# A two-layer kernel: the recurrence's table as scaled copies on ScalarE, a reordered prologue, silu taken directly, one scale operation fewer per tile

## What was changed

- The table is no longer made on GpSimd. `table_piece` makes its two terms in ScalarE copies of 64 columns with a scale for each partition, 64 copies in all: 16 ahead of the loop, and eight in each of six tiles of the loop. VectorE adds the two terms, once for each group.
- Prologue: on VectorE `quantise(0)` stands ahead of the angles, `quantise(1)` ahead of the unit circle, and `quantise(2)` ahead of w_down's rounding. TensorE's transposes and ScalarE's copies are reordered to suit, the second tile's gate and up product and the recurrence's first product stand ahead of the loop.
- ScalarE evaluates `Silu` in place of `Tanh`, so the operations on VectorE that multiply by (1 + tanh) fall away, for each tile and each group.
- For each tile one operation on the scales is left out: the reciprocal is taken from the scaled maximum, and a constant factor goes into w_down's copy.

The diff, without the renaming of a semaphore (`z0_read` to `g0_ready`) in three waits of TensorE:

```diff
@@ -662,9 +662,8 @@
             pool.tensor_copy(coarse[:, :, :], ang[:, 2:4, NF:NA]).then_inc(pool_step, 1)
             steps[0] += 5
             pool.wait_ge(pool_step, steps[0])
-            pool.tensor_tensor(fine[:, 0, :], fine[:, 0, :], one[:, 0:NF], ALU.add).then_inc(pool_step, 1)
-            pool.tensor_tensor(fine[:, 1, :], fine[:, 1, :], two[:, 0:NF], ALU.subtract).then_inc(pool_step, 1)
-            steps[0] += 2
+            pool.tensor_tensor(fine[:, 0, :], fine[:, 0, :], one[:, 0:NF], ALU.add).then_inc(fine_ready, 1)
+            pool.tensor_tensor(fine[:, 1, :], fine[:, 1, :], two[:, 0:NF], ALU.subtract).then_inc(fine_ready, 1)
 
             nr, ni = c(26), c(27)
             pool.wait_ge(act_step, 1)
@@ -684,23 +683,6 @@
             link(pool.tensor_scalar(bc_in[:, 1, :], bc_in[:, 1, :], c(30), None, ALU.mult))
             link(pool.tensor_scalar(bc_in[:, 0, :], bc_in[:, 0, :], c(29), None, ALU.mult))
             pool.tensor_tensor(bc_in[:, 0, :], bc_in[:, 0, :], bc_in[:, 1, :], ALU.add).then_inc(bc_ready, 1)
-
-            def table_of(g):
-
-                part = lambda y: y[:, g * GN:(g + 1) * GN]
-                n = NC // G
-                t3, s3 = (part(y).rearrange("p (a j) -> p a j", j=NF) for y in (table, table2))
-                f, co = ([y[:, i, :] for i in range(2)] for y in (fine, coarse[:, :, n * g:n * g + n]))
-                pool.tensor_tensor(t3, f[0].unsqueeze(1).broadcast_to([P, n, NF]), co[0].unsqueeze(2).broadcast_to([P, n, NF]),
-                                   ALU.mult).then_inc(pool_step, 1)
-                pool.tensor_tensor(s3, f[1].unsqueeze(1).broadcast_to([P, n, NF]), co[1].unsqueeze(2).broadcast_to([P, n, NF]),
-                                   ALU.mult).then_inc(pool_step, 1)
-                steps[0] += 2
-                pool.wait_ge(pool_step, steps[0])
-                pool.tensor_tensor(part(table), part(table), part(table2), ALU.add).then_inc(table_ready, 1)
-
-            for g in range(G):
-                table_of(g)
 
             blocks = lambda y: y.rearrange("p (k c) -> p k c", c=BL)
             spread = lambda y: y.unsqueeze(2).broadcast_to([P, I // BL, BL])
@@ -898,19 +880,20 @@
 
 
 
+            quantise(0)
+
             cos_at, sin_at, cs, sn = (ang[:, i, :] for i in range(4))
             dve.wait_ge(turns_ready, 1)
             link(dve.tensor_scalar(cos_at, sin_at, PI / 2, None, ALU.add))
             link(dve.tensor_scalar(cs, cos_at, PI, -2 * PI, ALU.is_gt, ALU.mult))
             link(dve.tensor_tensor(cos_at, cos_at, cs, ALU.add))
             dve.tensor_scalar(ang[:, 0:2, :], ang[:, 0:2, :], 3.1415925, -3.1415925, ALU.min, ALU.max).then_inc(angle_ready, 1)
-
             link(dve.tensor_tensor(c(28), c(0), c(0), ALU.mult))
             link(dve.tensor_tensor(c(25), c(1), c(1), ALU.mult))
             link(dve.tensor_tensor(c(28), c(28), c(25), ALU.add))
             dve.reciprocal(c(28), c(28)).then_inc(norm2_ready, 1)
 
-            quantise(0)
+            quantise(1)
 
             dve.wait_ge(angle_ready, 1)
             dve.wait_ge(sin_ready, 1)
@@ -921,7 +904,7 @@
             link(dve.tensor_tensor(cs, cs, cos_at, ALU.mult))
             dve.tensor_tensor(sn, sn, cos_at, ALU.mult).then_inc(unit_ready, 1)
 
-            quantise(1)
+            quantise(2)
 
             dve.wait_ge(w0_in, 16 * N_W0)
             dve.tensor_tensor(nwc[:, 1:2], nwc[:, 0:1], nwc[:, 1:2], ALU.mult).then_inc(dn_ready, 1)
@@ -940,7 +923,6 @@
             link(dve.tensor_tensor(wd_v, wd_v, wd_m, ALU.subtract))
             dve.tensor_tensor(wd_blocks(wd[:, :]), wd_blocks(wd_v), wd_over(wd_amax), ALU.mult).then_inc(wq_ready, 1)
 
-            quantise(2)
             quantise(3)
 
             def parts(k, g, src):
@@ -978,12 +960,9 @@
                 tl = slice(g * TG, (g + 1) * TG)
                 flat = lambda y: y[:, tl, :].rearrange("p t d -> p (t d)")
                 dve.wait_ge(g0_ready, g + 1)
-                dve.scalar_tensor_tensor(out=flat(tmp), in0=flat(tmp), scalar=1.0, in1=bank[6 + g % 2][:, :],
-                                         op0=ALU.add, op1=ALU.mult).then_inc(z0_read, 1)
-                dve.wait_ge(z0_read, g + 1)
                 dve.wait_ge(ssm_dve, 4 * g + 4)
                 link(dve.tensor_tensor(flat(tmp), flat(tmp), flat(up), ALU.mult))
-                link(dve.scalar_tensor_tensor(out=flat(x), in0=flat(tmp), scalar=0.5, in1=flat(x), op0=ALU.mult, op1=ALU.add))
+                link(dve.tensor_tensor(flat(x), flat(tmp), flat(x), ALU.add))
                 neg_mean(g, G + g)
 
             for t in range(T):
@@ -993,27 +972,24 @@
 
 
                 hm_t = ham[:, t % 3, :]
-                gated = count(dve.scalar_tensor_tensor(out=hb[:, b, :], in0=sg[:, b, :], scalar=1.0, in1=bank[2 * b][:, 0:I],
-                                                      op0=ALU.add, op1=ALU.mult))
+                hidden = count(dve.tensor_tensor(hb[:, b, :], sg[:, b, :], bank[2 * b + 1][:, 0:I], ALU.mult))
                 if t >= 1:
                     masked = exponents(t - 1)
-                dve.wait_ge(dve_step, gated)
-                hidden = count(dve.tensor_tensor(hb[:, b, :], hb[:, b, :], bank[2 * b + 1][:, 0:I], ALU.mult))
-                if t >= 1:
-                    magic_numbers(t - 1, masked)
                 dve.wait_ge(dve_step, hidden)
                 if t >= 3:
                     dve.wait_ge(hq_ready, t - 2)
                 dve.tensor_reduce(hm_t, hb[:, b, :].rearrange("p (k c) -> p k c", c=BL), X, ALU.max,
                                   apply_absolute_value=True).then_inc(h_ready, 1)
+                if t >= 1:
+                    magic_numbers(t - 1, masked)
                 dve.wait_ge(h_ready, t + 1)
-                shrunk = count(dve.tensor_scalar(hrs[:, b, :], hm_t, 1.0 / 6.0 / TIE, 2e-12 / TIE, ALU.mult, ALU.max))
-                dve.tensor_scalar(hm_t, hm_t, 1.0 / 6.0, 2e-12, ALU.mult, ALU.max).then_inc(hscale_ready, 1)
-                dve.wait_ge(dve_step, shrunk)
-                dve.reciprocal(hrs[:, b, :], hrs[:, b, :]).then_inc(hscale_ready, 1)
+                dve.tensor_scalar(hm_t, hm_t, 1.0 / 6.0 / TIE, 1e-12 / TIE, ALU.mult, ALU.max).then_inc(hscale_ready, 1)
+                dve.wait_ge(hscale_ready, 2 * t + 1)
+                dve.reciprocal(hrs[:, b, :], hm_t).then_inc(hscale_ready, 1)
 
                 if k == 0:
-                    dve.wait_ge(table_ready, g + 1)
+                    dve.wait_ge(table_ready, 2 * NC // G * (g + 1))
+                    link(dve.tensor_tensor(table[:, cols], table[:, cols], table2[:, cols], ALU.add))
                     dve.wait_ge(ssm_pe, 3 * g + 1)
                     dve.tensor_tensor(wz[:, :], table[:, cols], bank[5][:, :], ALU.mult).then_inc(ssm_dve, 1)
                 elif k == 1:
@@ -1268,56 +1244,66 @@
             for t in range(T):
                 act.activation(xn[:, t, :], x[:, t, :], ACT.Identity, scale=st[:, 4, t:t + 1],
                                bias=st[:, 11, t:t + 1]).then_inc(xn_ready, 1)
+            def rows_u(g):
+                for t in range(g * TG, (g + 1) * TG):
+                    act.activation(up[:, t, :], x[:, t, :], ACT.Identity, scale=st[:, 12, t:t + 1],
+                                   bias=st[:, 13, t:t + 1]).then_inc(u_ready, 1)
+
+            def columns_u(g):
+                act.wait_ge(u_tr, TG * (g + 1))
+                act.copy(xt[:, g * GN:(g + 1) * GN], bank[(2, 3, 6, 7)[g]][:, :]).then_inc(xt_copied, 1)
+
+            def columns_xq(g):
+                act.wait_ge(xq_tr, TG * (g + 1))
+                act.copy(xqt[:, g * GN:(g + 1) * GN], bank[(4, 5, 4, 4)[g]][:, :]).then_inc(xqt_copied, 1)
+
+            def hidden_silu(t):
+                b = t % 2
+                act.wait_ge(gu_done, t + 1)
+                if t >= 2:
+                    act.wait_ge(h_ready, t - 1)
+                act.activation(sg[:, b, :], bank[2 * b][:, 0:I], ACT.Silu).then_inc(sg_ready, 1)
+
+            def table_piece(g, half):
+
+                n = NC // G // 2
+                for m in range((2 * g + half) * n, (2 * g + half + 1) * n):
+                    for i, y in enumerate((table, table2)):
+                        act.wait_ge(fine_ready, 2)
+                        act.activation(y[:, m * NF:(m + 1) * NF], fine[:, i, :], ACT.Copy, scale=coarse[:, i, m:m + 1]).then_inc(table_ready, 1)
+
+            rows_u(0)
+            for k in range(2):
+                act.wait_ge(wgu_tr, NW // 2 * (k + 1))
+                act.copy(wt[:, k * I:(k + 1) * I], bank[k][:, 0:I]).then_inc(wt_copied, 1)
+            rows_u(1)
+            columns_u(0)
             act.wait_ge(angle_ready, 1)
             act.activation(ang[:, 2:4, :], ang[:, 0:2, :], ACT.Sin).then_inc(sin_ready, 1)
             act.wait_ge(rho_ones, 1)
             act.wait_ge(act_step, 1)
             act.mul(rho[:, :], rho[:, :], par[:, 6:7]).then_inc(rho_ready, 1)
-
-            def rows_u(g):
```

(113 more changed lines are left out.)

## What the kernel has to compute

```python
x  = hidden_states                       # 1 x 2048 x 128
xn = layernorm(x)
# s: diagonal complex recurrence, 32 states
u  = xn * rsqrt(mean(xn * xn) + 1e-6) * norm_weight
Lam_bar = exp(Lam * exp(log_step))       # complex
Bu = u @ B_bar.T                         # B_bar from Lam_bar, Lam, B
xs = scan(state = Lam_bar * state + Bu)  # along the tokens
s  = xn + 2 * (re(xs) @ C_re.T - im(xs) @ C_im.T) + D * u
# ffn: operands rounded to fp4 in blocks of 16, with one scale for each block
fp4  = lambda v: grid(v / scale) * scale # scale = max(max|v| / 6, 1e-12)
gate, up = fp4(xn) @ fp4(w_gate).T, fp4(xn) @ fp4(w_up).T    # 352 columns
h    = silu(gate) * up
x    = x + s * silu(fp4(h) @ fp4(w_down).T)
# layer 1: 16-head causal attention, and a top-1 mixture of 8 experts
```

## The kernel as it stood

| what | before |
|---|---|
| time, median of 3 runs | 659.32 us (659.31 to 662.4) |
| time of the profiled execution | 660.77 us |
| its span in the profile | 658.8 us |
| busy in the span: TensorE / VectorE / ScalarE / GpSimd | 533.9 / 531.2 / 410.1 / 269.5 us |
| prologue: start to the first VectorE operation of the loop | 66.7 us |
| loop and last residual, to the start of layer 1's attention | about 67 to 171 us |

### Its profile

One profiled execution on the slowest core, in us unless ns is written; L12 is line 12 of the kernel. 1 busy time (PEld: TensorE's weight loads), 2 busy tenths in 40 slices (PEclk: granted clock), 3 DMA queues, 4 the chain that ended last, 5 costly groups with the idle time before them and its releaser, 6 DMA issues.

```text
span 658.8 us, 13344 instructions
## 1 busy us (share of the span) xinstructions
PE 533.9 (81%) x4678; PEld 254.5 (39%) x4678; DVE 531.2 (81%) x859; ACT 410.1 (62%) x889; POOL 269.5 (41%) x356
## 2 busy tenths in 40 slices
PE   0050787777898798889899999999999999999895
PEld 0030464455663443323434444443443433433232
DVE  4699799997967998998999998999999899931015
ACT  5561223437135076776577877677777777699994
POOL 1759387681005630000124536345344344430570
PEclk9985888887968999999899999999999999999999
DMA  5400000003221242000412323223222213210112
GB/s 137 129 1 0 0 1 1 0 12 116 91 63 59 71 117 52 17 16 2 130 43 60 86 58 86 54 68 80 61 51 74 71 50 82 64 45 5 33 38 64
DMA packets 33325, 36.07 MB, mean 55 GB/s; under 512 B 6808, under 2 KB 25752, under 8 KB 33256
## 3 DMA queue, kind: packets, MB, share of 16 engines
q1 hardware_dynamic: 26174, 19.04, 10.2%
q0 software_dynamic: 6176, 15.72, 9.7%
q10 hardware_dynamic: 912, 0.46, 0.2%
HBM read 26.75 MB, written 8.45 MB: 53 GB/s over the span
## 4 chain that ended last, share of the span: by engine, by line
PE 41%; DVE 35%; ACT 12%; issue 7%; POOL 3%; DMA 1%; SPq 1%; DVEq 0%; ACTq 0%; POOLq 0%
DVE pmax L1139 14%; PE psum L1676 12%; ACT pt L1432 9%; PE psum L1635 6%; PE psum L1659 6%; PE psum L1754 3%; PE psum L1759 2%; PE psum L1654 2%; PE psum L1630 2%; DVE mlp_mem L970 1%; ACT tmp L1254 1%; DVE mlp_mem L974 1%; PE psum L1624 1%; DVE ham L1007 1%; DVE pmax L1136 1%
## 5 line engine op out<-in xcount | busy, mean ns | idle before, releaser
L1432 ACT ACTIVATE pt<-psum 128x512 f32<-128x512 f32 (+2 forms) x576 | 290.8, 597 | 98.0 <-PE psum L1659 95.3
L1139 DVE TENSOR_REDUCE pmax<-psum 128x2 f32<-128x1024 f32 (+1 forms) x256 | 291.7, 1186 | 24.1 <-PE psum L1635 22.6
L1676 PE MATMUL psum<-pt,v 128*9 128x512 f32 (+3 forms) x1280 | 146.7, 533 | 0.0
L1659 PE MATMUL psum<-qa_mem,ka_mem 59*128 59x512 bf16 (+3 forms) x640 | 106.4, 351 | 10.8 <-ACT pt L1432 8.1
L1635 PE MATMUL psum<-ka_mem,qa_mem 56*128 56x512 bf16 (+3 forms) x640 | 106.1, 350 | 7.1 <-DVE pmax L1139 4.8
L757 POOL DMA_INDIRECT mlp_mem<-in_L_ffn_W,widx x46 | 44.9, 975 | 75.7 <-DVE wgu_mem L1189 67.8
L764 POOL TENSOR_TENSOR mlp_mem<-xt 128x512 f32<-128x512 f32 x23 | 29.3, 1272 | 84.8 <-ACT xt L1415 84.7
L1659 PEld LDWEIGHTS psum<-qa_mem,ka_mem 59*128 59x128 bf16 x640 | 33.4, 95 | 63.2 <-ACT pt L1432 31.1
L1635 PEld LDWEIGHTS psum<-ka_mem,qa_mem 56*128 56x128 bf16 x640 | 33.7, 94 | 57.5 <-DVE pmax L1139 26.7
L773 POOL CAST nparts<-nmax 128x16 bf16<-128x16 f32 x16 | 4.1, 256 | 112.8 <-DVE nmax L1146 112.8
L1477 PE MATMUL psum<-consts,tmp 128*128 128x128 f32 x16 | 4.4, 433 | 55.4 <-DVE tmp L868 55.4
(11 more groups left out here) (280 smaller groups left out, 837.7 us busy)
## 6 DMA issues: line engine op xcount, KB each, us to landing
qk_scratch<-xqt SPq DMA_DIRECT2D x8, 384.0 KB, 2.5
ka_mem<-qk_scratch SPq DMA_DIRECT2D x16, 192.0 KB
qa_mem<-qk_scratch SPq DMA_DIRECT2D x64, 48.0 KB
moe_in<-zero SPq DMA_DIRECT2D x23, 64.0 KB, 1.6
wgu_mem<-moe_in SPq DMA_DIRECT2D x23, 64.0 KB
moe_out<-wgu_mem SPq DMA_DIRECT2D x23, 64.0 KB, 1.5
x<-in_L_attn_hidden_states SPq DMA_DIRECT2D x4, 256.0 KB, 5.5
out_dram<-x SPq DMA_DIRECT2D x4, 256.0 KB, 2.3
```

Of the source, the lines that this page charges most:

```text
L1139: dve.tensor_reduce(pmax[:, u % 2, TG * jj + i:n:2 * TG, cc:cc + 1], pair[:, :, 0:w], X, ALU.max).then_inc(max_taken, 1)
L1432: act.activation(prob[:, at:at + nh, off:GN], src, ACT.Exp).then_inc(p_ready, 1)
L1659: ins = pe.matmul(scores[b][:, i, :], ka[rows, kt // TG, 2 * q + j, kt % TG * P:(kt % TG + 1) * P], qa[rows, 2 * q + j, off:GN], start=kt ...
L1676: ins = pe.matmul(bank[6][32 * j:32 * j + V1, off:GN], v9[:, kt, HQ * q + j, :], prob[:, HQ * (s % 3) + j, off:GN], start=(kt == 0), stop= ...
```

## Timing with the edit

Change in run time: -3.1%.

The kernel takes 641.77 us (median of 4 runs, 637.81 to 643.89) where the kernel before took 660.86 us in the same comparison (4 runs, 659.31 to 665.96). The ratio is 0.9691, 95% interval 0.9616 to 0.9766: faster by 3.1%. The profiled execution of the change took 643.89 us, its span is 641.9 us.

A forecast was written before the change was run, and what follows sets the result against it. The prediction took VectorE to bound the kernel in prologue and loop; 12.5 us from the prologue, 8 from the loop's operations and 1.5 from idle time at its start made 22 us, so 637 us, range 629 to 646.

The forecast's parts named there:

- The bounding engine: Prologue and loop: VectorE bounds the kernel in both, busy 18.45 of 19 us from 48 to 67 us.
- the prologue: Ahead of the loop: 8.5 us from the quantise blocks and 4.66 us of idle time, together 13, counted as 12.5 us.
- the loop's two terms: Loop: net 8 us from VectorE's operations, and 1 to 2 us less idle time at its start.
- Without the recurrence's table on GpSimd the last two fp4 rounding blocks (`quantise`) should take 5 us each again.: Prologue, VectorE: the last two quantise blocks fall from about 9.4 to about 5 us each, saving 8.5 us.
- the four additions that the table then costs VectorE: Loop, VectorE: adding the table halves costs as much as the four group gate operations, 0.63 us each, or twice that.
- The first rounding block should fill the idle time ahead of the angles.: Prologue, VectorE: the first quantise block fills the 4.66 us gap before the angles come.
- The loop's idle time at its start should shrink by 1 to 2 us.: Loop's start, VectorE: idle time shrinks by 1 to 2 us because the first recurrence product comes earlier.
- The gate operations should be worth 8.1 us, the scale operation 2.7, net 8 us.: Loop, VectorE: removed gate operation saves 8.1 us, removed scale operation 2.7; net 8 after additions and slower forms.
- The 1 to 3 us that the prediction set aside for slower VectorE operations: Loop: VectorE's slower forms beside a relatively busier GpSimd give back 1 to 3 us.
- Layer 1 should only move earlier.: Layer 1, behind the loop: it should only move earlier.
- The way to end slower, loads of ScalarE's function table between silu and the copies around it,: Loop, ScalarE: some 32 reloads of 1.28 us add about 41 us, for 678 us; chance of slower 0.03.
- the 0.3 us that the prediction estimated: ScalarE: the 64 scaled copies cost perhaps 0.3 us each, estimated from 0.40 us for a 128x128 copy.

## Looking back

### Why the prediction was right in direction and size, and where its terms were off

The main cause of the gain: from the fp4 rounding in the prologue to the end of layer 0 VectorE's program sets the time, and the change took idle time and slowed work out of it. The first maximum of layer 1's attention starts at 152.5 us in place of 172.3, 19.8 us earlier; the kernel took 641.77 us in place of 660.86, ratio 0.9691 (0.9616 to 0.9766). The predicted 637 us with a range of 629 to 646 was for a gain of 22 us; the medians differ by 19.1. The bounding engine and the prologue were foreseen, and the loop's two terms were off in opposite directions. That these errors nearly cancelled in the sum is luck.

- **Without the recurrence's table on GpSimd the last two fp4 rounding blocks (`quantise`) should take 5 us each again.** Right. They took about 9.4 us each beside the table and 5.3 to 5.4 us in the change. With the table moved alone, the loop started at 58.7 us in place of 66.7. Put back on GpSimd in the change, it made the last step of a block take 1.63 us in place of 0.69. The prediction booked the four additions that the table then costs VectorE under the loop; with the table moved alone these additions and a longer wait for TensorE behind the loop gave 2.2 us back, so 5.8 us arrived at layer 1.
- **The first rounding block should fill the idle time ahead of the angles.** Right: 4.66 us of VectorE's idle time became 0.81. Together the prologue gave 11.7 us where 12.5 was predicted.
- **The loop's idle time at its start should shrink by 1 to 2 us.** Mis-sized, too low. VectorE's waits for the recurrence's products in the loop were 4.2 us before, 3.39 of it at the start, and are 1.0 us in the change (0.2, 0.6 and 0.2 us), so 3.2 us went. The new order did this: with the table moved alone the wait was still 3.27 us, and with the order added it was gone. Gap and wait together make most of the 7.5 us that the order is worth between two pairs of kernels that differ in it.
- **The gate operations should be worth 8.1 us, the scale operation 2.7, net 8 us.** The gate operations went, and the four of the groups were paid for by four table additions of 0.63 us, as predicted. The scale operation is the step that failed: the two of before took 6.0 us together in 16 tiles, the one that is left takes 7.6, so 2.7 us predicted became a loss of 1.6. The 1 to 3 us that the prediction set aside for slower VectorE operations do not cover this swing of 4.3. The change also moves the rounding constants behind the block maximum, a step that the prediction gave no term. The scale operation now follows directly on these constants, which end with a GpSimd subtraction, and so it often meets the GpSimd multiplication that comes next and waits for it to end: 0.77 or 0.78 us in eight tiles, 0.17 or 0.18 in the eight where nothing ran on GpSimd beside it. In the kernel before with the loop's edits alone (silu, gate, scale, place of the constants) it took 473 ns on the mean, as in the change (472). Moving the constants back ahead of the maximum brought it to 206 ns, and put the constants at 816 ns in place of 565; the loop became 2.2 us longer.

  In seven kernels VectorE's operations of this form (TENSOR_SCALAR, for each tile) took 26.0 to 26.8 us of the loop with four of them in a tile, and 27.5 to 29.5 with three, so leaving one out saved nothing. Whether that is owed to the scale operation or to the gate operations that went with it stays open, as no run takes out one alone. The loop gave 7.9 us in all; with 3.2 us of waits gone that leaves about 4.7 us for the operations, not 8.
- **Layer 1 should only move earlier.** Not in the profiled execution: it took 489.4 us in place of 486.5. Its last 11.9 us ran with 0.63 of the full clock granted to TensorE, and twelve products at the end took 1.4 us longer than before. Seven profiled executions of kernels with the same layer 1 gave 483.9 to 489.4 us for it, in step with the clock granted there: 483.9 and 484.5 us at 0.99, 485.0 to 488.6 at 0.98, 489.4 at 0.97. So this is the spread between executions and no effect of the change that these runs can show.
- **The way to end slower, loads of ScalarE's function table between silu and the copies around it,** did not come: there are ten loads before and ten after, 1,283 ns each. The Trainium skill, "ScalarE activation tables: per-element evaluation and per-set limits", section "What a function is on this engine", states the same 1283 ns between two sets, and that with the same operands the instruction costs the same whichever table is read; the same ten loads and 0.46 us for a tile's silu as for its tanh agree.

The parts nearly add up. To the first maximum the loop's edits alone gave 4.9 us, the table alone 5.8, and the order 7.5 to 7.6, measured as the difference of two kernels each time; that makes 18.3, and the change gave 19.8. The missing 1.5 us match the wait for TensorE at the loop's start: the loop's edits are worth 6.4 us on top of table and order, where that wait is gone, and 4.9 alone, where it grew by 1.46 us. Open is the order on the kernel before alone, which was not run.

### What to carry to other kernels

Moving elementwise work off GpSimd paid twice here, where VectorE is full: VectorE's own operations beside it got their speed back (9.4 to 5.4 us for a block), and GpSimd came free for what follows in its own program (with the table back on it, VectorE waited 4.14 us for GpSimd's first multiplication of the loop). Where VectorE and GpSimd run side by side in a loop, do not count a small VectorE operation as its busy time: if it waits for GpSimd's operations, leaving it out or moving its neighbour can hand the wait to the next one, as here, where three such operations in a tile cost no less than four. Before pricing work that is taken out, look for the wait behind it: in the loop of this kernel a wait for TensorE of 3.39 us grew to 4.85 when the work ahead of it was cut, and only a new order removed it.

### What the runs showed of the hardware that was not expected

A VectorE operation of 128x22 numbers took 0.17 us or 0.78 us, depending on whether a GpSimd multiplication of 128x352 had ended or begun just ahead of it; the 16 tiles of the loop fall into eight of each, with nothing between. The 64 scaled copies of ScalarE took 337 ns each by the group's mean, but 16 in a row took 3.93 us, 246 ns from one to the next, less than the 0.3 us that the prediction estimated. The same layer 1 took 483.9 to 489.4 us in seven executions, a spread of 5.5 us, which is more than the 4.9 us that the loop's edits alone were worth.
